# Index arithmetic moved into the context's projections, first stacks loaded in pieces, later weights loaded during attention 1

### What does this kernel compute?

```python
x = x + tanh(g_xattn[0]) * L0_xattn(layernorm(x), ctx, ...)    # masked self-attention (1), then attention to ctx (2)
x = x + tanh(g_ffn[0])   * L0_ffn(layernorm(x), index_b, index_t, ...)   # x_moe = x[index_b, index_t]; final.at[index].set(...)
x = x + tanh(g_xattn[1]) * L1_xattn(layernorm(x), ctx, ctx, ...)   # attention (3), keys and values from ctx
x = x + tanh(g_ffn[1])   * L1_ffn(layernorm(x), ...)

# in an attention, for 16 heads of 16 features
K = einsum('bse,hed->bhsd', xk, Wk); V = ...; Q = ...
att = softmax(where(causal, -inf, Q K^T) / sqrt(n))
out = relu(concat(att V) @ Wo + bo)
```

### Which lines change?

The index arithmetic is cut into three pieces, put after chunks 0, 1 and 2 of pass C; its buffers move from the arena's first words to those of stackK[1]. GpSimd's fill of stackK[1]'s last rows comes after chunk 2 and waits for it. The twelve loads of the first stacks (k1, q1) are issued two and two after chunks 0, 1 and 2 of pass C's stores, and the load of v1 after chunk 3's. The 23 loads of later weights are no longer issued at the start, but one by one between the transfers of attention 1, from step 20 on; the waits for them move to where they are first used, and the tanh of the gates to the start of group 2.

```diff
         if run == 1:
+            self.sp += [(20 + 0.7 * k, "later", k) for k in range(23)]
...
-        row_id = region(0, (M,))
-        mtmp = region(3400, (M,))
-        idx_i = region(2304, (2, M + R), I32)
+        row_id, mtmp = region(12288, (M,)), region(12800, (M,))
+        idx_b, tmp = region(13312, (M + R,)), region(13832, (M + R,))
+        idx_i = region(14352, (2, M + R), I32)
...
-            for dst, src in weights_later:
-                sp.dma_start(dst, src).then_inc(sem("later_in"), 16)
...
-            def load_kv(a, g):
+            def load_kv(a, g, blocks=range(7)):
...
-            def load_q(a, g, chunk=None):
+            def load_q(a, g, chunk=None, blocks=range(6)):
...
+                    elif kind == "later":
+                        dst, src = weights_later[what]
+                        sp.dma_start(dst, src).then_inc(sem("later_in"), 16)
...
                     store_parts("C", c, 1, "k3")
                     store_v(c, 1)
                     store_v(c, 2)
+                    if c < NC - 1:
+                        load_kv(1, 0, range(2 * c, 2 * c + 2))
+                        load_q(1, 0, None, range(2 * c, 2 * c + 2))
+                load_kv(1, 0, (6,))
...
             sp.wait_ge(v_out[0], START + 16 * NC)
-            load_kv(1, 0)
-            load_q(1, 0)
             pass_c()
...
+            sp.wait_ge(sem("index_made"), START + 2)
             attend(1)
...
-                if c < 2:
+                if c % 2 == 0:
                     pool.wait_ge(part_lo, START + 8 + 2 * c + 2)
-                    pool.memset(stackK[c][QROWS:QROWS + 3, :, :], 1.0).then_inc(sem("ones_made"), 1)
-                    pool.wait_ge(sem("ones_made"), START + c + 1)
+                    if c == 2:
+                        pool.wait_ge(sem("index_made"), START + 2)
+                    pool.memset(stackK[c // 2][QROWS:QROWS + 3, :, :], 1.0).then_inc(sem("ones_made"), 1)
+                    pool.wait_ge(sem("ones_made"), START + c // 2 + 1)
...
-            act.wait_ge(sem("later_in"), START + W_LATER)
-            act.activation(tg[:, :], tg[:, :], ACT.Tanh).then_inc(sem("tanh_done"), 1)
...
+                    if run == 1 and s == plan.start[2 * NC]:
+                        act.wait_ge(sem("later_in"), START + W_LATER)
+                        act.activation(tg[:, :], tg[:, :], ACT.Tanh).then_inc(sem("tanh_done"), 1)
...
-            pe.wait_ge(sem("later_in"), START + W_LATER)
...
             def b1_o(ring, c, cc):
+                if c == 0:
+                    pe.wait_ge(sem("later_in"), START + W_LATER)
...
             for c in range(1, NC):
                 pass_a(c)
             dve.wait_ge(weights_c, START + W_CTX)
-            for c in range(NC):
-                pass_c(c)
+            pass_c(0)
+            read_index()
+            pass_c(1)
+            for r in range(R):
+                first_entry(r)
+            pass_c(2)
+            rows_to_move()
+            pass_c(3)
...
             def add_wo(ring, c, half):
+                if c == 0 and half == 0:
+                    dve.wait_ge(sem("later_in"), START + W_LATER)
+                    dve.wait_ge(sem("tanh_done"), START + 1)
```

More of the change, by code:

```diff
@@ L613, in _ @@
                 sp.dma_start(dst, src).then_inc(weights_c, 16)
-            for dst, src in weights_later:
-                sp.dma_start(dst, src).then_inc(sem("later_in"), 16)
+            assert len(weights_later) == 23
             def store_parts(p, c, k, name, chunk=None):
@@ L644, in load_kv @@
                     sp.wait_ge(sem("acc_out_1"), START + NC * (gi - 1))
[L645 to L651, removed]
-            def load_q(a, g, chunk=None):
+                for blk in blocks:
+                    if blk < 6:
+                        sp.dma_start(stackK[half][D * blk:D * blk + D, :, :],
+                                     scr_qk[f"k{a}"][K_PARTS[blk], g * 64:g * 64 + 64, :]
+                                     .rearrange("(h d) q -> d h q", d=D)).then_inc(sem(f"kv_in_{half}"), 16)
+                    else:
+                        sp.dma_start(vg[half].rearrange("p k h d -> p k (h d)"),
+                                     scr_v[f"v{a}"][:, g * 128:g * 128 + 128].rearrange("(k p) n -> p k n", p=P))\
+                          .then_inc(sem(f"kv_in_{half}"), 16)
+            def load_q(a, g, chunk=None, blocks=range(6)):
                 at, n, done = (0, S, sem(f"q_in_{g % 2}")) if chunk is None else (chunk * CH, CH, sem(f"q{a}_in_{chunk}"))
-                for blk in range(6):
+                for blk in blocks:
                     sp.dma_start(stackQ[g % 2][D * blk:D * blk + D, :, at:at + n],
@@ L1664, in _, with read_index, first_entry @@
             pass_a(0)
[L1666 to L1679, removed]
+            def read_index():
+                dve.wait_ge(consts, START + N_CONST)
+                dve.wait_ge(sem("index_in"), START + 48)
+                link(dve.tensor_copy(code[:, :], idx_i[:, 1, :]))
+                link(dve.tensor_scalar(tmp, code[:, :], 0.0, float(S), ALU.is_lt, ALU.mult))
+                link(dve.tensor_tensor(code[:, :], code[:, :], tmp, ALU.add))
+                link(dve.tensor_copy(idx_b, idx_i[:, 0, :]))
+                link(dve.tensor_scalar(tmp, idx_b, 0.0, None, ALU.is_equal))
+                link(dve.tensor_scalar(idx_b, idx_b, -1.0, None, ALU.is_equal))
+                link(dve.tensor_tensor(tmp, tmp, idx_b, ALU.add))
+                link(dve.scalar_tensor_tensor(out=code[:, :], in0=code[:, :], scalar=1.0, in1=tmp,
+                                              op0=ALU.add, op1=ALU.mult))
+            def first_entry(r):
                 link(dve.tensor_scalar(mtmp, code[:, 0:M], code[:, M + r:M + r + 1], None, ALU.is_equal))
@@ L1682, in _, with rows_to_move @@
                 link(dve.tensor_reduce(first_code[:, r:r + 1], mtmp, AX.X, ALU.min))
[L1683 to L1691, removed]
+            def rows_to_move():
+                link(dve.tensor_tensor(first_code[:, :], first_code[:, :], entry_id[:, :], ALU.is_equal))
+                link(dve.tensor_tensor(first_code[:, :], first_code[:, :], code[:, M:M + R], ALU.mult))
+                link(dve.tensor_scalar(sc[:, 0, 0:R], first_code[:, :], 0.0, 2.0 * S, ALU.is_equal, ALU.mult))
+                link(dve.scalar_tensor_tensor(out=sc[:, 0, 0:R], in0=first_code[:, :], scalar=-1.0, in1=sc[:, 0, 0:R],
+                                              op0=ALU.add, op1=ALU.add))
+                link(dve.tensor_scalar(sc[:, 1, 0:R], code[:, M:M + R], 1.0, -1.0, ALU.max, ALU.add))
+                dve.tensor_copy(scatter_at[:, :], sc[:, 0, 0:R]).then_inc(sem("index_made"), 1)
+                dve.tensor_copy(gather_at[:, :], sc[:, 1, 0:R]).then_inc(sem("index_made"), 1)
             for c in range(1, NC):
@@ L1877, in attend @@
                 dve.memset(rec[:, 0:1], 0.0).then_inc(sem(f"normed_{run}"), 1)
-            dve.wait_ge(sem("later_in"), START + W_LATER)
-            dve.wait_ge(sem("tanh_done"), START + 1)
             attend(1)
```

### What does the profiler show before the change?

The page is one execution under the profiler, slowest core; times in us unless marked ns, Lnnn a source line. Parts: engine busy times, 40 slices in busy tenths (PEclk is TensorE's granted clock), DMA queues, the critical chain, the costliest instruction groups (busy, mean ns, idle before and its releaser), DMA issues.

```text
span 2325.0 us, 33440 instructions
## 1 busy us (share of the span) xinstructions
PE 2160.7 (93%) x11786; PEld 824.0 (35%) x11786; DVE 1744.8 (75%) x3313; ACT 1210.8 (52%) x1353; POOL 304.8 (13%) x467
## 2 busy tenths in 40 slices
PE   4859999999999999999999889679999999999999
PEld 2532333333333333333333345323333333333365
DVE  6459888887677988888887557588888888886221
ACT  2323566665544666666664442116666666666511
POOL 2431114212222000000000003210000000002000
PEclk8977999999989999999999899868999999999999
DMA  7875031503004205004001313225005013010000
GB/s 211 195 262 74 2 56 20 69 7 47 22 21 80 36 2 74 2 11 65 2 1 74 45 38 109 73 77 74 2 1 74 1 25 50 2 42 1 1 18 18
DMA packets 96974, 115.37 MB, mean 50 GB/s; under 512 B 11871, under 2 KB 80370, under 8 KB 96434
## 3 DMA queue, kind: packets, MB, share of 16 engines
q1 hardware_dynamic: 95730, 110.37, 23.0%
q0 software_dynamic: 1088, 2.89, 0.5%
HBM read 70.43 MB, written 43.06 MB: 49 GB/s over the span
## 4 chain that ended last, share of the span: by engine, by line
PE 80%; DVE 13%; issue 2%; DMA 1%; ACT 1%; SPq 1%; POOL 1%; DVEq 0%; POOLq 0%; ACTq 0%
PE ps L1379 22%; PE ps L1357 20%; PE ps L1419 18%; DVE mxb L1813 8%; PE ps L1290 4%; PE ps L1539 4%; PE ps L1551 2%; PE ps L1297 1%; PE ps L1239 1%; PE ps L1486 1%; PE ps L1389 1%; PE ps L1280 1%; PE ps L1247 1%; PE ps L1291 1%; DMA scr_v<-arena 1%
## 5 line engine op out<-in xcount | busy, mean ns | idle before, releaser
L1813 DVE TENSOR_REDUCE mxb<-ps 128x1 f32<-128x512 f32 (+4 forms) x2304 | 1356.4, 646 | 142.7 <-PE ps L1357 119.6
L1077 ACT ACTIVATE arena<-ps 128x1024 f32<-128x1024 f32 (+4 forms) x1152 | 1076.8, 985 | 706.1 <-PE ps L1419 704.3
L1357 PE MATMUL ps<-arena 96*128 96x512 bf16 (+2 forms) x2688 | 780.0, 348 | 41.2 <-DVE mxb L1813 26.7
L1419 PE MATMUL ps<-arena 99*128 99x512 bf16 (+3 forms) x2304 | 647.9, 375 | 7.6 <-DMA arena<-scr_m 7.0
L1379 PE MATMUL ps<-arena 128*32 128x512 f32 (+4 forms) x4608 | 600.0, 593 | 2.9 <-POOL arena L922 1.7
L1357 PEld LDWEIGHTS ps<-arena 96*128 96x128 bf16 x2688 | 217.1, 98 | 643.3 <-issue 518.9
L1419 PEld LDWEIGHTS ps<-arena 99*128 99x128 bf16 (+1 forms) x2304 | 214.2, 99 | 245.8 <-ACT arena L1077 33.7
L860 POOL CAST mparts<-mneg 16x128 bf16<-16x128 f32 x48 | 13.4, 280 | 1164.7 <-DVE mneg L1827 1154.6
L1379 PEld LDWEIGHTS ps<-arena 128*32 128x32 f32 (+1 forms) x4608 | 91.1, 108 | 200.9 <-issue 172.9
L829 POOL TENSOR_TENSOR rs<-ve,mhalf 128x4 f32<-128x4 f32 (+1 forms) x34 | 35.2, 1035 | 434.7 <-DVE ve L1722 271.4
L1539 PE MATMUL ps<-xT,arena 128*128 128x512 f32 x192 | 83.2, 593 | 0.0
(11 more groups left out here) (222 smaller groups left out, 1334.8 us busy)
## 6 DMA issues: line engine op xcount, KB each, us to landing
arena<-scr_k SPq DMA_DIRECT2D x72, 256.0 KB, 8.4
arena<-scr_q SPq DMA_DIRECT2D x60, 256.0 KB, 13.2
scr_v<-arena SPq DMA_DIRECT2D x12, 1024.0 KB, 5.7
arena<-scr_v SPq DMA_DIRECT2D x12, 1024.0 KB, 17.6
scr_k<-arena SPq DMA_DIRECT2D x36, 256.0 KB, 3.2
scr_q<-arena SPq DMA_DIRECT2D x36, 256.0 KB, 2.3
arena<-scr_q SPq DMA_DIRECT2D x48, 64.0 KB, 2.4
scr_m<-mparts SPq DMA_DIRECT2D x144, 4.0 KB, 1.4
```

The source lines that it names most:

```text
L1077: act.activation(probs[2 * (s % 2) + pair][0:kn, :, c0:CH], ps[0:kn, 2 * pair:2 * pair + 2, c0:CH], ACT.Exp, scale=scales[plan.units[u][0] ...
L1357: mm = pe.matmul(ps[:, b, at:at + n], sq[0:QROWS, j, q0:q0 + P], sk[0:QROWS, j, kb * CH:kb * CH + n], start=True, stop=not masked)
L1419: mm = pe.matmul(ps[0:kn, j, c0:CH], sk[0:QROWS + 3, j, kt * P:kt * P + kn], sq[0:QROWS + 3, j, qc * CH + c0:qc * CH + CH], start=True, st ...
L1813: dve.tensor_reduce(dst, ps[:, b, 0:nj * n].rearrange("p (j n) -> p j n", j=nj), AX.X, ALU.max).then_inc(ring_free, 1)
```

### What were the times without the change?

| | us |
|---|---|
| median of 3 executions | 2323.57 (2318.25 to 2323.6) |
| the profiled execution, time | 2327.01 |
| its span | 2325.0 |
| its mean granted clock | 0.958 |
| PE busy | 2160.7 (93%) |
| DVE busy | 1744.8 (75%) |
| ACT busy | 1210.8 (52%) |
| first row tile of attention 1 starts at | 163.06 |

### What did the forecast say?

No engine is full at first; then the DMA becomes the limit, v1 last in line. Pass A's last store at 75, plus 69 transfers, 5 holes, 2 landing: first row tile about 150 instead of 163, so 2312 us (2299 to 2320).

### Faster or slower?

New time over old: 0.9969, so close to no change.

The changed kernel takes 2314.82 us (median of 5 runs, 2313.28 to 2317.23) against 2323.60 for the kernel before beside it (5 runs, 2318.25 to 2327.97). The ratio is 0.9969, with a 95% interval of 0.9956 to 0.9981: 7.2 us less, between 4.4 and 10.2.

The account below looks back on a forecast made before the run.

Parts of the forecast that it names:

- 15.2 us out of pass A, in which TensorE has nothing: Pass A: index arithmetic, 33.10 to 48.37, is taken away, 15.2 us with no other VectorE piece running and TensorE idle.
- The stall of 20.8 us: Pass C: VectorE's 20.8 us wait for chunk 0's stores behind thirteen loads goes, but doesn't come back whole; DMA becomes limit.
- The pieces should cost 2 to 3 us: Pass C: index pieces of 6, 8 and 1 us cost 2 to 3 us, as VectorE waits some 10 per chunk.
- The sum: Start to first row tile of attention 1: about 150 us instead of 163, 13 us gained; whole kernel 2312 us.
- 75 us for the landing of pass A's last store: End of pass A: its last store lands at 75 us instead of about 90.
- 69 of transfers: DMA, after pass A's last store: stacks about 25 us, v1 about 4.5, stores about 10 per chunk; all 69 us.
- 5 of holes: DMA in pass C: some 5 us of holes while chunk 0 is computed.
- 2 of landing: Before the first row tile: 2 us of landing, after the transfers and holes.
- Later weights: Their loads leave the start, where they delayed only stores nobody awaited; amid attention they and the tanh may cost 1 to 2 us.

Follow-up runs that it names:

- the kernel in which the fill met VectorE's last copy: The changed kernel with GpSimd's fill of stackK[1] put after its pieces of chunk 3 instead of chunk 2: 2311.60 us, ratio 0.9961 to the kernel before.

### Why was the prediction right, and where a step was off?

The main cause of the measured outcome: the index arithmetic left the path of pass A, which gave 15.9 us, and chunk 1 of pass C became 17.9 us shorter, for TensorE's stall there shrank from 21.2 to 3.9 us; but only 10.2 us are left at the first row tile, because the values v1, which every row tile needs, are now loaded last, behind 3.5 MB of stores on a DMA that is full from 90 to 150 us. With v1's load alone put ahead of the context's projections, the row tile started at 143.73 us instead of 152.85 and the kernel took 2298.4 us, a ratio of 0.9915 to the kernel before; with GpSimd's fill moved instead, behind VectorE's last copy, so that it slowed no work of pass C's end, the last projection ended 6.0 us earlier and the row tile stayed at 152.82.

- **15.2 us out of pass A, in which TensorE has nothing.** Right in size: pass C starts at 65.51 instead of 81.42. But TensorE worked into these 15.2 us, to 38.79, and then waited 14.21; the other 1.7 us of the 15.9 are the stretch behind the wait, which took 6.03 us (53.00 to 59.03) at a granted clock of 0.72 and now takes 4.33 (38.79 to 43.12) at 1.00. With the arithmetic put back alone pass C started at 81.57, and the kernel's ratio to the kernel before was 1.0017 (1.0000 to 1.0035).
- **The stall of 20.8 us doesn't come back whole, since the DMA becomes the limit and v1 is last in line.** Right, and the step that carried the forecast: row tiles forecast at about 150, measured 152.85, with a wait of 12.76 us for v1. The runs make the sentence sharper: it is v1's place, more than the sum of the transfers, for with the same bytes and v1's load put ahead of pass C the row tile started at 143.73. The Trainium skill (SBUF — State Buffer, section "Door 1: The DMA port swizzle") says that a transfer's rate goes by how many of 16 ports its partitions reach. Its table has 4 ports for partitions 0 to 15, a limit of some 109 GB/s and a measured 104 at 1 MiB. The trace has 114 to 122 GB/s where loads of 16 partitions prevail, a little above.
- **"The pieces should cost 2 to 3 us", the three pieces of the index arithmetic in pass C.** This step failed. VectorE does wait some 10 us in a chunk, but only 6.1 of them (3.37, 1.62 and 1.08) ahead of the copy of v2 that TensorE waits for. The piece of 4.5 us, together with 3.7 us by which a fill by GpSimd slowed a copy of VectorE's, overran that in chunk 1, and the piece of 7.9 us in chunk 2: TensorE's wait for the copy rose from 1.32 us to 3.93 and 4.25, and the projection behind it ran at a lower granted clock (0.68 in chunks 1 and 2, 1.00 in chunk 0), 5.41 us instead of 3.72. Chunk 1 took 20.5 us where chunk 0 took 16.2, and chunk 2 took 20.2 instead of 15.6. Chunk 3 lost 8.4 us more, most of it to a cast that took 6.23 us instead of 0.69 beside GpSimd's fill of stackK[1]. With all loads put ahead of pass C these 13.0 us (4.6 in chunk 2, 8.4 in chunk 3) stood open: the row tile started at 158.31, only 4.8 us earlier than before. In the changed kernel the wait for v1 covers most of them, so the sum came out near in spite of the error. That the error would stay hidden was not forecast; it is luck.
- **The sum.** 13 us forecast at the row tile, 10.2 measured; 2312 us forecast, 2314.8 measured, within 2299 to 2320. The terms of the row tile's start (75 us for the landing of pass A's last store, 69 of transfers, 5 of holes and 2 of landing) add up to 151, not 150, and behind the 75 us the DMA took 78 us, to 153, at 243 GB/s in the mean, where they have 76. The 2 to 3 us for the pieces of the index do not stand in this sum.
- **Later weights: 1 to 2 us lost amid attention, nothing gained at the start.** Nothing was gained: with the arithmetic put back in pass A and the weights still gone from the start, pass C starts 0.15 us later than before. What they cost is within noise: 2162.4 us from row tile to end against 2161.9, where kernels alike in that stretch differ by up to 9.5 us.

The two parts of the change need each other. With the index moved and the loads of the first stacks all ahead of pass C, the row tile came 4.8 us earlier than in the kernel before; with the loads in pieces and the index in its old place, 1.0 us later; with both, 10.2 us earlier.

### What carries over to other kernels?

Before spreading loads between stores, ask which of them the next stage waits for and put that one first: an equal sum of bytes in another order was worth 9.1 us at the row tile here. Idle time of an engine is worth only what lies ahead of the instruction that somebody waits for, so place side work behind that instruction, not merely in a stage with slack. And when a shortened delay doesn't move the end, look at the wait behind it: when the fill was moved, six us saved on the last projection became six us more of waiting for v1.

### What did the runs show of the hardware?

GpSimd's fill (3 partitions, 8192 bfloat16, 6.9 us) stops some instructions of VectorE and not others. A copy or cast of 128x1024 float32 from SBUF, 0.69 us alone, took 4.41, 6.23 and 7.04 us beside it and ended within 0.6 us of it; additions that read PSUM kept their 1.23 us, and so did a subtraction of two operands in SBUF (at 126.40 in the changed kernel), which took 3.02 us beside GpSimd's own subtraction (at 133.81). The kernel before had the same collision (4.40 us at 99.11), where nothing hung on it. The Trainium skill (SBUF — State Buffer, section "SBUF: two separate sides") calls the port pair that VectorE and GpSimd share "an exclusive lock, not a bandwidth split". The trace agrees, in the kernel in which the fill met VectorE's last copy: the copy ran from 135.84 to 142.88, the fill from 135.41 to 142.33, and the 0.55 us behind it are a little less than the copy's own 0.69.

TensorE's clock was lower behind such gaps. After the idle 3.93 us before the v3 projection of chunk 1 the granted clock was 0.68 in the mean from 97.0 to 102.3 us, between 0.5 (1.2 GHz) and 1 (2.4 GHz), and the projection took 5.41 us; after the idle 1.32 us before that of chunk 0 the clock stayed at 1.00 and it took 3.72. In these two chunks a gap of some 4 us, 3.93 and 4.25, cost 1.7 us more.
